# Interleaving the two halves of the attention weights in blocks of 128, and splitting the partial key tile with the rest

## The chip, the cores and the metric

The kernel runs on one core of a Trainium2 chip (trn2). The metric is the device time of one execution in microseconds. Three runs of the kernel before took 261.96, 262.06 and 259.81 us; the median is 261.96.

Engine names in the profile: PE is TensorE (PEld its weight loads), DVE is VectorE, ACT is ScalarE, POOL is GpSimd, SP is SyncE, which here only issues DMAs.

## The reference, cut to what matters

Two batches of 512 tokens with 128 features attend, in eight heads of 128, to 77 media tokens and to themselves, so each query has 512 + 77 = 589 keys. Behind the attention stands a mixture of eight experts and a shared one. The change concerns the attention alone:

```python
kv_input = jnp.concatenate([xn, ln], axis=1)
kv = kv_input @ Wkv + bkv
sim = jnp.einsum('bhid,bhjd->bhij', q, k)          # q scaled by DH ** -0.5
attn = jax.nn.softmax(sim, axis=-1)                # over 589 keys
out = jnp.einsum('bhij,bhjd->bhid', attn, v)
...
x = x + jnp.tanh(g_xattn[0]) * attention(ctx, layernorm(x))
x = x + jnp.tanh(g_ffn[0]) * experts(layernorm(x))
```

Matrix products keep nearly float32 precision on 16-bit operands: each operand is split into a high half and a low half in float16, and a product is three matmuls (high by high, high by low, low by high).

## The kernel before

A **unit** is one head of one batch, 16 in all. A unit has four query tiles of 128 queries. The work on one query tile `t` of unit `u` goes through these stages:

- `scores` (PE): six matmuls write the 589 scores of the tile to one of two PSUM buffers `ps_s`; three cover the 512 token keys, three the 77 media keys.
- `row_maximum` (DVE, L685): copies the scores, scaled by a negative constant, to `w_att` in SBUF and takes the row minimum along, for the shift.
- `exponentials` (ACT, L465): exponentiates the row in place and sums it.
- `row_recip` (DVE, L692 and L694): once for the four tiles, the factors `scaled`.
- `high`: the high half, `halves[.., 0, :]`, 512 columns in float16. Tiles 0, 1 and 2 on POOL (L309), tile 3 on ACT (L471).
- `low` (DVE, L700): the low half, `halves[.., 1, :]`: the weight times its factor less the high half, both read from SBUF.
- `transposed` (SP, L235): a transposing DMA turns the 128 x 1024 halves of the tile into `pt`, keys in partitions.
- `weigh` (PE): twelve matmuls of 128 columns with the values, summed in `ps_o`.

The 77 media keys are not a whole tile of 128 and go another way. After its three `high`, POOL runs `context` for the four tiles of the unit at once: a product with the factors (L317), the cast to the high half (L320) and the difference (L321), each on 4 x 77 = 308 columns, with a wait between them. PE turns the result in eight transposes (`turn_context`, L1028), ACT copies it to `pt_c` (`keep_context`, L478), and PE weighs it in three matmuls.

`w_att` holds the weights of two units, 589 columns for a query tile, four tiles for a unit. Before the attention starts, its first 3072 columns hold the projections Wq, Wk and Wv.

The order on each engine is written out by hand and is held together by counting semaphores. A **turn** handles several units at once: in turn `u`, PE computes the scores of unit `u+2` and weighs unit `u`; DVE takes the maxima of unit `u+2` and makes the low halves of unit `u+1`; ACT exponentiates unit `u+2` and makes the fourth high half of `u+1`; POOL makes three high halves and the context of one unit. On DVE the order in a turn is: reciprocals, maximum 0, maximum 1, low 0, maximum 2, low 1, maximum 3, low 2, low 3, then a piece of other work (in the loop, the low half of a block of expert weights, L708). On PE it is, for each `t`: scores `t`, `weigh` `t`, and after `weigh` 0 the context transposes; `weigh` of the context comes last. Eight turns run in a loop, six are written out with parts of the output, the second layernorm and the routing between them, and two more finish the attention while the first experts start. Among these parts are `ln_factors` and `branch_weights` on POOL, the latter with a power function (L338).

Four waits matter here. `low` waits for the `high` of its tile. SP waits for the `low` of the tile and then issues the DMA. `weigh` waits until the DMA has landed (`landed`). `turn_context` waits for POOL's context (`ctx_split`), and DVE's maximum 0 waits for it too, since it overwrites the weights from which the context is read.

The functions around the change:

Of the kernel before, what the change touches and what calls it, by code (L numbers as in the profile page):

```python
# [22 lines left out]
KEYS = SEQ + CTX  # L23
KT = QT + 1
HI_POOL, HI_ACT = (0, 1, 2), [3]

# [55 lines left out]
def flamingo_layer(nc, d, out):  # L82
    ctx = ExitStack()
    with ctx:
# [42 lines left out]

        w_att = sb("w_att", [P, 2 * QT * KEYS])
        wq_t, wk_t, wv_t = (w_att[:, n * INNER:(n + 1) * INNER] for n in range(3))
# [4 lines left out]
        v_hi, v_lo = sb("v_hi", [P, V_COLS], F16), sb("v_lo", [P, V_COLS], F16)  # L134
        probs = w_att[:, :].rearrange("p (a t k) -> p a t k", a=2, t=QT)
        shift = sb("shift", [P, 2 * QT])
# [3 lines left out]

        halves = sb("halves", [P, 2, QT, 2, SEQ], F16)
        ctx_p = sb("ctx_p", [P, QT, CTX])
        ctx_h = sb("ctx_h", [P, 2, 2, QT, CTX], F16)
        pt = sb("pt", [P, 2, 2 * QT, SEQ], F16)
# [57 lines left out]
        hi_pool, hi_act, lo_done = sem("hi_pool"), sem("hi_act"), sem("lo_done")  # L202
        ctx_split, ctx_turned, ctx_kept = sem("ctx_split"), sem("ctx_turned"), sem("ctx_kept")
        landed = [[sem(f"landed{p}{t}") for t in range(QT)] for p in range(2)]
# [12 lines left out]
        @block.sync  # L217
        def _(sp):
            def token_tiles(a, b):
                return a[b].rearrange("(t p) d -> p t d", p=P)  # L220

            sp.dma_start(x_tok[:, 0:QT, :], token_tiles(d["x"], 0)).then_inc(ld_x[0], 16)
            sp.dma_start(wk_t, d["wk_t"]).then_inc(ld_wk, 16)
            sp.dma_start(wq_t, d["wq_t"]).then_inc(ld_wq, 16)
            sp.dma_start(x_tok[:, QT:, :], token_tiles(d["x"], 1)).then_inc(ld_x[1], 16)
            sp.dma_start(wv_t, d["wv_t"]).then_inc(ld_wv, 16)
            sp.dma_start(wo[:, :, :], d["L0_xattn_Wo"].rearrange("(h e) o -> e h o", e=P)).then_inc(ld_wo, 16)
            sp.dma_start(w_raw[:, W_SLOTS * INTER:], d["w_ffn"]).then_inc(ld_ffn, 16)

            def transposed(u, t, p):  # L230

                sp.wait_ge(lo_done, u * QT + t + 1)
                if u > 1:
                    sp.wait_ge(weighed, (u - 1) * QT + t + 1)
                sp.dma_start_transpose(pt[:, p, :, t * P:(t + 1) * P],  # L235
                                       halves[:, p, t, :, :].rearrange("q a k -> q (a k)")).then_inc(landed[p][t], 16)

            for u in range(UNITS):
                for t in range(QT):
                    transposed(u, t, u % 2)  # L240

            sp.wait_ge(y_added, BRANCHES)
            sp.dma_start(token_tiles(out, 0), xm[:, 0:QT, :]).then_inc(stored, 16)
            for half in range(2):
                t = slice(half * QT // 2, (half + 1) * QT // 2)
                sp.wait_ge(y_added, BATCH * BRANCHES + half)
                sp.dma_start(token_tiles(out, 1)[:, t, :], xm[:, QT + t.start:QT + t.stop, :]).then_inc(stored, 16)
            sp.wait_ge(stored, 16 * 3)
# [3 lines left out]
        def _(pool):  # L252
            pool.memset(zeros[:, :], 0.0).then_inc(zeros_ready, 1)
            pool.memset(ident[:, :], 0.0).then_inc(pool_step, 1)
            pool.memset(ones[:, :], 1.0)
            pool.memset(minus_half[:, :], -0.5)
            pool.memset(euler[:, :], math.e)
# [45 lines left out]
            def high(u, t, p):  # L303

                if t == 0:
                    pool.wait_ge(scaled_ready, u + 1)
                if u > 1:
                    pool.wait_ge(landed[p][t], u // 2 * 16)
                pool.tensor_scalar(halves[:, p, t, 0, :], probs[:, p, t, 0:SEQ], scaled[:, p * QT + t:p * QT + t + 1], 1.0,  # L309
                                   ALU.mult, ALU.mult).then_inc(hi_pool, 1)  # L310

            def context(u, p):

                factors = scaled[:, p * QT:(p + 1) * QT].rearrange("q (t o) -> q t o", o=1).broadcast_to([P, QT, CTX])
                if u:
                    pool.wait_ge(ctx_split, u)
                step(pool.tensor_tensor(ctx_p[:, :, :], probs[:, p, :, SEQ:], factors, ALU.mult))  # L317
                if u > 1:
                    pool.wait_ge(ctx_turned, u - 1)
                step(pool.tensor_copy(ctx_h[:, p, 0, :, :], ctx_p[:, :, :]))  # L320
                pool.tensor_tensor(ctx_h[:, p, 1, :, :], ctx_p[:, :, :], ctx_h[:, p, 0, :, :], ALU.subtract).then_inc(ctx_split, 1)  # L321

# [45 lines left out]
            def turn(u, p):  # L368
                for t in HI_POOL:
                    high(u, t, p)  # L370
                context(u, p)

# [17 lines left out]
        def _(act):  # L390
# [70 lines left out]
            def exponentials(u, t, p):  # L461

                c, e = bass.ds(p * QT + t, 1), w_att[:, bass.ds((p * QT + t) * KEYS, KEYS)]
                act.wait_ge(shift_ready, u * QT + t + 1)
                act.activation(e, e, ACT.Exp, scale=-1.0, bias=shift[:, c], accum_out=denom[:, c]).then_inc(exp_done, 1)  # L465

            def high(u, t, p):
                act.wait_ge(scaled_ready, u + 1)
                if not isinstance(u, int) or u > 1:
                    act.wait_ge(landed[p][t], pair_of(u) * 16)  # L470
                act.activation(halves[:, p, t, 0, :], probs[:, p, t, 0:SEQ], ACT.Copy,  # L471
                               scale=scaled[:, p * QT + t:p * QT + t + 1]).then_inc(hi_act, 1)
# [108 lines left out]
        def _(dve):  # L581
# [97 lines left out]
            def row_maximum(u, t, p, bank):  # L679

                c = bass.ds(p * QT + t, 1)
                dve.wait_ge(scores_ready, u * QT + t + 1)
                if not (isinstance(u, int) and u < 2) and t == 0:
                    dve.wait_ge(ctx_split, u - 1)
                dve.tensor_scalar(w_att[:, bass.ds((p * QT + t) * KEYS, KEYS)], ps_s[bank][:, 0:KEYS], -EXP_SCALE, None,  # L685
                                  ALU.mult, ALU.min, accum_out=shift[:, c]).then_inc(shift_ready, 1)
# [9 lines left out]
            def low(u, t, p):  # L696

                done, order = (hi_pool, HI_POOL) if t in HI_POOL else (hi_act, HI_ACT)
                dve.wait_ge(done, u * len(order) + order.index(t) + 1)
                dve.scalar_tensor_tensor(halves[:, p, t, 1, :], probs[:, p, t, 0:SEQ], scaled[:, p * QT + t:p * QT + t + 1],  # L700
                                         halves[:, p, t, 0, :], ALU.mult, ALU.subtract).then_inc(lo_done, 1)

# [214 lines left out]
        def _(pe):  # L917
# [101 lines left out]
            def turn_context(u, p):  # L1019

                pe.wait_ge(ctx_split, u + 1)
                if not isinstance(u, int) or u > 0:
                    pe.wait_ge(ctx_kept, u)
                dst = ps_t[0][:, :].bitcast(F16)
                for t in range(QT):
                    for a in range(2):
                        at = a * SEQ + t * P
                        last = pe.transpose(dst[0:CTX, at:at + P], ctx_h[:, p, a, t, :], ident_h[:, :])  # L1028
                last.then_inc(ctx_turned, 1)

            def weigh(u, p, t):
# [7 lines left out]
                for k in range(QT) if t < QT else [QT]:  # L1039
# [6 lines left out]
                    if t < QT:  # L1046
                        q = slice(t * P, (t + 1) * P)
                        last = split_product(ps_o[:, bass.ds(dst_at, P)], (v_hi[:, v], v_lo[:, v]),
                                             (pt[:, p, k, q], pt[:, p, QT + k, q]), start=False, stop=False)
                    else:  # L1050
# [185 lines left out]
```

## Time and profile before

| | |
|---|---|
| median of three runs | 261.96 us |
| profiled execution | 259.93 us, span 258.1 us |
| PE busy | 231.7 us, 90% of the span |
| DVE busy | 218.6 us, 85% |
| ACT busy | 163.3 us, 63% |
| POOL busy | 124.9 us, 48% |
| `low`, L700, 64 of them | 55.3 us, mean 885 ns |
| `high` on POOL, L309, 48 of them | 34.8 us, mean 743 ns |
| context on POOL, L317, L320, L321, 16 each | 15.6, 9.1 and 15.6 us |
| granted TensorE clock, mean | 0.987 |

The span runs from the first to the last instruction; the execution's own time is some 1.8 us longer. Busy times of engines overlap, so a column of shares says nothing of what sets the end; for that one follows a stretch in order of time. Up to 47 us the kernel prepares keys, queries and values; the loop of eight turns lies between about 54 and 113 us, the written-out turns follow until about 182 us, and the expert part fills the rest. A mean over a line mixes undisturbed instructions with delayed ones.

### The profile page before, as it was taken

How to read it: one execution, taken by the hardware profiler on the slowest of the kernel's cores; microseconds unless marked ns; L12 is line 12 of the kernel's file. 1: busy time of each engine (PE TensorE's matmuls, PEld its weight loads, DVE VectorE, ACT ScalarE, POOL GpSimd, SP SyncE). 2: the span in 40 equal slices, each digit the busy share in tenths (PEclk: the TensorE clock that was granted, in tenths of full speed). 3: DMA queues.
4: the chain of work that ended last, by engine and by line, in shares of the span. 5: the costliest groups of instructions: out<-in, count | busy, mean ns of one | idle time of the engine just before them, and what ended most of it. 6: DMA issues, size and time to landing. Idle time of an engine off the chain costs nothing.

```text
span 258.1 us, 6634 instructions
## 1 busy us (share of the span) xinstructions
PE 231.7 (90%) x2198; PEld 151.0 (58%) x2198; DVE 218.6 (85%) x503; ACT 163.3 (63%) x305; POOL 124.9 (48%) x172
## 2 busy tenths in 40 slices
PE   7769999699999999994997959979999999999992
PEld 2726344366676776763765737656667566566562
DVE  1899999999999999986697699886598999778785
ACT  1579799477778877757357438745556466565651
POOL 4550000655556775537246756659873950322311
PEclk9999999889999999999899999999999999999999
DMA  6970000198777677884396576879000000100001
GB/s 229 410 330 3 1 1 0 36 129 165 139 134 133 131 143 134 163 152 92 62 127 116 112 136 128 120 127 145 3 1 0 3 0 0 43 1 0 0 0 41
DMA packets 71547, 23.82 MB, mean 92 GB/s; under 512 B 67758, under 2 KB 71015, under 8 KB 71399
## 3 DMA queue, kind: packets, MB, share of 16 engines
q1 hardware_dynamic: 71328, 23.47, 44.3%
q8 instruction: 11, 0.18, 0.3%
q10 hardware_dynamic: 199, 0.09, 0.1%
q14 instruction: 9, 0.07, 0.1%
HBM read 6.26 MB, written 0.52 MB: 26 GB/s over the span
## 4 chain that ended last, share of the span: by engine, by line
PE 42%; DVE 28%; issue 9%; ACT 7%; DMA 6%; POOL 4%; DVEq 1%; SPq 1%; ACTq 0%; POOLq 0%
DVE halves L700 7%; PE ps_o L920 6%; PE ps_s L920 6%; PE ps_s L922 6%; PE ps_s L921 6%; PE ps_o L922 5%; PE ps_o L921 5%; DVE x_tok L863 5%; DMA pt<-halves 5%; ACT g_hi L553 4%; DVE v_lo L840 4%; DVE w_att L685 3%; DVE z L604 2%; PE ps_t L1028 2%; PE ps_t L920 2%
## 5 line engine op out<-in xcount | busy, mean ns | idle before, releaser
L309 POOL TENSOR_SCALAR halves<-w_att,scaled 128x512 f16<-128x512 f32 x48 | 34.8, 743 | 76.1 <-DVE scaled L694 73.8
L465 ACT ACTIVATE w_att<-w_att,shift 128x589 f32<-128x589 f32 (+1 forms) x64 | 50.0, 782 | 28.8 <-DVE w_att L685 28.2
L700 DVE SCALAR_TENSOR_TENSOR halves<-w_att,scaled,halves 128x512 f16<-128x512 f32 x64 | 55.3, 885 | 3.1 <-POOL halves L309 3.1
L685 DVE TENSOR_SCALAR_CACHE_REDUCE w_att<-ps_s 128x589 f32<-128x589 f32 (+1 forms) x64 | 48.9, 766 | 10.5 <-PE ps_s L922 10.1
L920 PE MATMUL ps_o<-pt,v_hi 128*128 128x128 f16 x256 | 48.4, 223 | 6.7 <-DMA pt<-halves 5.8
L921 PE MATMUL ps_o<-pt,v_hi 128*128 128x128 f16 x256 | 48.0, 221 | 0.0
L922 PE MATMUL ps_o<-pt,v_lo 128*128 128x128 f16 x256 | 48.0, 221 | 0.0
L920 PE MATMUL ps_s<-kv_hi,g_hi 128*128 (+2 forms) x128 | 37.9, 297 | 4.2 <-DVE w_att L685 4.2
L921 PE MATMUL ps_s<-kv_lo,g_hi 128*128 (+2 forms) x128 | 37.8, 296 | 0.0
L548 ACT ACTIVATE v_hi<-ps_s 128x512 f32<-128x512 f32 x36 | 21.5, 597 | 22.9 <-PE ps_s L922 22.7
L365 POOL TENSOR_TENSOR g_lo<-v_lo,g_hi 128x512 f16<-128x512 f32 x13 | 15.7, 1211 | 36.7 <-ACT g_hi L553 36.6
L922 PE MATMUL ps_s<-kv_hi,g_lo 128*128 (+2 forms) x128 | 32.0, 296 | 0.0
L920 PEld LDWEIGHTS ps_o<-pt,v_hi 128*128 (+1 forms) x256 | 25.3, 99 | 10.5 <-DMA pt<-halves 7.2
L840 DVE SCALAR_TENSOR_TENSOR v_lo<-ps_s,v_hi 128x512 f32<-128x512 f32 x36 | 23.6, 679 | 6.1 <-ACT v_hi L548 6.1
L920 PE MATMUL ps_s<-qk_hi,w_s 128*128 128x512 f16 x72 | 27.4, 380 | 0.8 <-DVE v_lo L840 0.7
L553 ACT ACTIVATE g_hi<-v_lo 128x512 f16<-128x512 f32 x36 | 22.3, 629 | 8.0 <-DVE v_lo L840 7.7
L921 PE MATMUL ps_s<-qk_lo,w_s 128*128 128x512 f16 x72 | 27.3, 379 | 0.0
L922 PE MATMUL ps_s<-qk_hi,w_s 128*128 128x512 f16 x72 | 27.3, 379 | 0.0
L845 DVE TENSOR_TENSOR g_lo<-v_lo,g_hi 128x512 f16<-128x512 f32 x23 | 20.3, 889 | 7.4 <-ACT g_hi L553 7.0
L921 PEld LDWEIGHTS ps_o<-pt,v_hi 128*128 (+1 forms) x256 | 25.4, 99 | 0.1
L922 PEld LDWEIGHTS ps_o<-pt,v_lo 128*128 (+1 forms) x256 | 25.3, 99 | 0.1
L920 PE MATMUL ps_t<-w_s,g_hi 128*128 (+1 forms) x136 | 23.6, 219 | 0.1
(172 smaller groups left out, 529.1 us busy)
## 6 DMA issues: line engine op xcount, KB each, us to landing
w_s<-in_w_ffn SPq DMA_DIRECT2D x1, 3456.0 KB, 15.5
pt<-halves SPq DMA_TRANSPOSE x64, 3.2
x_tok<-in_x SPq DMA_DIRECT2D x2, 256.0 KB, 4.8
w_att<-in_wk_t SPq DMA_DIRECT2D x1, 512.0 KB, 4.6
w_att<-in_wq_t SPq DMA_DIRECT2D x1, 512.0 KB, 5.6
w_att<-in_wv_t SPq DMA_DIRECT2D x1, 512.0 KB, 6.8
pt<-in_L_xattn_Wo SPq DMA_DIRECT2D x1, 512.0 KB, 7.8
out<-x_tok SPq DMA_DIRECT2D x1, 256.0 KB, 2.6
```

What stands on the lines that cost most here:

```text
L309: pool.tensor_scalar(halves[:, p, t, 0, :], probs[:, p, t, 0:SEQ], scaled[:, p * QT + t:p * QT + t + 1], 1.0, ALU.mult, ALU.mult).then_inc ...
L365: pool.tensor_tensor(h_lo[:, p, 0, :], h_f[:, p, 0, :], h_hi[:, p, 0, :], ALU.subtract).then_inc(h_lo_done[0], 1)
L465: act.activation(e, e, ACT.Exp, scale=-1.0, bias=shift[:, c], accum_out=denom[:, c]).then_inc(exp_done, 1)
L548: act.activation(silu[:, p, i, :], ps_s[i][:, 0:SEQ], ACT.Silu, scale=1.0 / (S_X * S_W)).then_inc(silu_done, 1)
L553: act.activation(h_hi[:, p, i, :], h_f[:, p, i, :], ACT.Copy).then_inc(h_hi_done, 1)
L685: dve.tensor_scalar(w_att[:, bass.ds((p * QT + t) * KEYS, KEYS)], ps_s[bank][:, 0:KEYS], -EXP_SCALE, None, ALU.mult, ALU.min, accum_out=sh ...
L700: dve.scalar_tensor_tensor(halves[:, p, t, 1, :], probs[:, p, t, 0:SEQ], scaled[:, p * QT + t:p * QT + t + 1], halves[:, p, t, 0, :], ALU. ...
L840: dve.scalar_tensor_tensor(h_f[:, p, i, :], ps_s[i][:, SEQ:], S_H / (S_X * S_W), silu[:, p, i, :], ALU.mult, ALU.mult).then_inc(h_done, 1)
L845: dve.tensor_tensor(h_lo[:, p, i, :], h_f[:, p, i, :], h_hi[:, p, i, :], ALU.subtract).then_inc(h_lo_done[i], 1)
L920: pe.matmul(dst, w[0], x[0], start=start, stop=False)
L921: pe.matmul(dst, w[0], x[1], start=False, stop=False)
L922: return pe.matmul(dst, w[1], x[0], start=False, stop=stop)
```

## The change

The halves of a query tile get five blocks of 128 keys for four, and inside each block the high and the low part stand beside each other: `halves` goes from [2, 4, 2, 512] to [2, 4, 5, 2, 128]. The rows of `w_att` are padded from 589 to 640 columns, so that the 77 media keys and 51 unused columns form the fifth block. `high` and `low` then work on 640 columns, media keys included. The `context` function on POOL is gone, with its two buffers and its semaphore `ctx_split`. PE transposes the media block out of `halves` and waits for the last `low` of the unit instead. The DMA takes the first four blocks, and `weigh` picks the rows of `pt` in their new order. `high` waits for an earlier `turn_context`, as that now reads `halves`. DVE's maximum 0 no longer waits. POOL sets the columns of `w_att` from 3072 on to zero at the start.

```diff
+PADDED = KT * P
...
-        w_att = sb("w_att", [P, 2 * QT * KEYS])
+        w_att = sb("w_att", [P, 2 * QT * PADDED])
...
-        probs = w_att[:, :].rearrange("p (a t k) -> p a t k", a=2, t=QT)
+        probs = w_att[:, :].rearrange("p (a t k c) -> p a t k c", a=2, t=QT, k=KT)
...
-        halves = sb("halves", [P, 2, QT, 2, SEQ], F16)
-        ctx_p = sb("ctx_p", [P, QT, CTX])
-        ctx_h = sb("ctx_h", [P, 2, 2, QT, CTX], F16)
+        halves = sb("halves", [P, 2, QT, KT, 2, P], F16)
...
-                                       halves[:, p, t, :, :].rearrange("q a k -> q (a k)")).then_inc(landed[p][t], 16)
+                                       halves[:, p, t, 0:QT, :, :].rearrange("q k a c -> q (k a c)")).then_inc(landed[p][t], 16)
...
+            pool.memset(w_att[:, 3 * INNER:], 0.0)
...
                 if u > 1:
                     pool.wait_ge(landed[p][t], u // 2 * 16)
-                pool.tensor_scalar(halves[:, p, t, 0, :], probs[:, p, t, 0:SEQ], scaled[:, p * QT + t:p * QT + t + 1], 1.0,
+                    pool.wait_ge(ctx_turned, u - 1)
+                pool.tensor_scalar(halves[:, p, t, :, 0, :], probs[:, p, t, :, :], scaled[:, p * QT + t:p * QT + t + 1], 1.0,
                                    ALU.mult, ALU.mult).then_inc(hi_pool, 1)
-
-            def context(u, p):
...
-                context(u, p)
...
-                act.activation(halves[:, p, t, 0, :], probs[:, p, t, 0:SEQ], ACT.Copy,
+                    act.wait_ge(ctx_turned, u - 1)
+                act.activation(halves[:, p, t, :, 0, :], probs[:, p, t, :, :], ACT.Copy,
...
-                if not (isinstance(u, int) and u < 2) and t == 0:
-                    dve.wait_ge(ctx_split, u - 1)
...
-                dve.scalar_tensor_tensor(halves[:, p, t, 1, :], probs[:, p, t, 0:SEQ], scaled[:, p * QT + t:p * QT + t + 1],
-                                         halves[:, p, t, 0, :], ALU.mult, ALU.subtract).then_inc(lo_done, 1)
+                dve.scalar_tensor_tensor(halves[:, p, t, :, 1, :], probs[:, p, t, :, :], scaled[:, p * QT + t:p * QT + t + 1],
+                                         halves[:, p, t, :, 0, :], ALU.mult, ALU.subtract).then_inc(lo_done, 1)
...
-                pe.wait_ge(ctx_split, u + 1)
+                pe.wait_ge(lo_done, u * QT + QT)
...
-                        last = pe.transpose(dst[0:CTX, at:at + P], ctx_h[:, p, a, t, :], ident_h[:, :])
+                        last = pe.transpose(dst[0:CTX, at:at + P], halves[:, p, t, QT, a, 0:CTX], ident_h[:, :])
...
-                                             (pt[:, p, k, q], pt[:, p, QT + k, q]), start=False, stop=False)
+                                             (pt[:, p, 2 * k, q], pt[:, p, 2 * k + 1, q]), start=False, stop=False)
```

## Rows read from the trace of the kernel before

**Rows 1.** The page: busy time, share of the span and instructions of each engine.

```profile
PE 231.7 (90%) x2198; PEld 151.0 (58%) x2198; DVE 218.6 (85%) x503; ACT 163.3 (63%) x305; POOL 124.9 (48%) x172
```

**Rows 2.** Windows: stretch, length, busy us per engine, PE clock, DMA share, GB/s.

```profile
84.80:99.60 14.80, 14.52 (x168) 10.20 (x166) 14.15 (x31) 11.20 (x23) 9.22 (x13) 1.00 0.74 140
113.00:182.00 69.00, 57.46 (x649) 41.33 (x646) 52.62 (x129) 38.09 (x72) 41.04 (x51) 0.98 0.70 118
```

**Rows 3.** Timeline, one loop turn: start, duration (us), engine, line, operation [idle before].

```profile
87.17 0.76 DVE L685 TENSOR_SCALAR_CACHE_REDUCE w_att<-ps_s 128x589 f32<-128x589 f32 x1
...
90.69 0.10 PEld L920 LDWEIGHTS ps_o<-pt,v_hi 128*128 x1 [0.28 <-issue]
...
91.68 0.61 PE L1028 MATMUL ps_t<-ident_h,ctx_h 128*77 128x128 f16 x8
...
93.08 0.77 DVE L685 TENSOR_SCALAR_CACHE_REDUCE w_att<-ps_s 128x589 f32<-128x589 f32 x1 [0.23 <-PE ps_s L922]
...
93.78 0.92 DVE L700 SCALAR_TENSOR_TENSOR halves<-w_att,scaled,halves 128x512 f16<-128x512 f32 x1
94.63 0.76 DVE L685 TENSOR_SCALAR_CACHE_REDUCE w_att<-ps_s 128x589 f32<-128x589 f32 x1
...
96.93 1.40 DVE L700 SCALAR_TENSOR_TENSOR halves<-w_att,scaled,halves 128x512 f16<-128x512 f32 x2
```

**Rows 4.** The transposing DMAs (L235), all 64: from issue to landing.

```profile
DMA to landing us min/median/max: 3.0/3.2/5.0
```

**Rows 5.** Timeline of POOL in that turn.

```profile
92.14 2.03 POOL L309 TENSOR_SCALAR halves<-w_att,scaled 128x512 f16<-128x512 f32 x3 [2.64 <-DVE scaled L694]
94.13 1.14 POOL L317 TENSOR_TENSOR ctx_p<-w_att,scaled 128x308 f32<-128x308 f32 x1
...
95.86 1.09 POOL L321 TENSOR_TENSOR ctx_h<-ctx_p,ctx_h 128x308 f16<-128x308 f32 x1
```

**Rows 6.** Timeline of DVE and of POOL where two instructions start nearly together.

```profile
57.97 1.00 DVE L700 SCALAR_TENSOR_TENSOR halves<-w_att,scaled,halves 128x512 f16<-128x512 f32 x1
57.99 0.44 POOL L320 CAST ctx_h<-ctx_p 128x308 f16<-128x308 f32 x1
...
116.38 2.53 POOL L309 TENSOR_SCALAR halves<-w_att,scaled 128x512 f16<-128x512 f32 x3 [4.52 <-DVE scaled L694]
...
117.60 0.75 DVE L700 SCALAR_TENSOR_TENSOR halves<-w_att,scaled,halves 128x512 f16<-128x512 f32 x1
```

**Rows 7.** Groups by form (count, busy, mean ns), one line's min/median/max, timeline at the start.

```profile
L708 DVE SCALAR_TENSOR_TENSOR w_s<-w_s x8 | 7.6, 945 | 0.0
L612 DVE TENSOR_TENSOR kv_lo<-kv_f,kv_hi 128x512 f16<-128x512 f32 x2 | 1.4, 684 | 0.2 <-ACT kv_hi L410 0.2
...
L309 POOL TENSOR_SCALAR halves<-w_att,scaled x48: 694/695/1193, 47.3 to 171.9; 128x512 f16<-128x512 f32 x48
...
0.72 0.53 POOL L253 MEMSET zeros<- 128x512 f16 x1 [0.29 <-POOLq L1229]
1.30 5.11 PE L927 MATMUL ps_t<-zeros 128*128 128x512 f16 x13 [1.30 <-POOL zeros L253]
5.69 0.20 POOL L278 TENSOR_SCALAR rstd<-mv 128x4 f32<-128x4 f32 x1 [2.89 <-DVE mv L599]
```

**Rows 8.** Timeline of DVE: three of the `low` outside the loop.

```profile
129.33 1.14 DVE L700 SCALAR_TENSOR_TENSOR halves<-w_att,scaled,halves 128x512 f16<-128x512 f32 x1
...
147.19 1.18 DVE L700 SCALAR_TENSOR_TENSOR halves<-w_att,scaled,halves 128x512 f16<-128x512 f32 x1 [2.14 <-POOL halves L309]
...
171.27 4.22 DVE L700 SCALAR_TENSOR_TENSOR halves<-w_att,scaled,halves 128x512 f16<-128x512 f32 x4 [0.83 <-POOL halves L309]
```

**Rows 9.** Timeline of POOL and DVE behind the last `low`.

```profile
176.09 5.44 POOL L338 TENSOR_TENSOR expo<-euler,diff 128x32 f32<-128x32 f32 x1
177.63 1.47 DVE L845 TENSOR_TENSOR g_lo<-v_lo,g_hi 128x512 f16<-128x512 f32 x2
```

More of the change, by code:

```diff
@@ L202, in flamingo_layer @@
         hi_pool, hi_act, lo_done = sem("hi_pool"), sem("hi_act"), sem("lo_done")
-        ctx_split, ctx_turned, ctx_kept = sem("ctx_split"), sem("ctx_turned"), sem("ctx_kept")
+        ctx_turned, ctx_kept = sem("ctx_turned"), sem("ctx_kept")
         landed = [[sem(f"landed{p}{t}") for t in range(QT)] for p in range(2)]
@@ L308, in high @@
                     pool.wait_ge(landed[p][t], u // 2 * 16)
-                pool.tensor_scalar(halves[:, p, t, 0, :], probs[:, p, t, 0:SEQ], scaled[:, p * QT + t:p * QT + t + 1], 1.0,
+                    pool.wait_ge(ctx_turned, u - 1)
+                pool.tensor_scalar(halves[:, p, t, :, 0, :], probs[:, p, t, :, :], scaled[:, p * QT + t:p * QT + t + 1], 1.0,
                                    ALU.mult, ALU.mult).then_inc(hi_pool, 1)
-            def context(u, p):
[L314 to L321, printed above, removed]
             def ln_factors(b):
@@ L461, in exponentials @@
             def exponentials(u, t, p):
-                c, e = bass.ds(p * QT + t, 1), w_att[:, bass.ds((p * QT + t) * KEYS, KEYS)]
+                c, e = bass.ds(p * QT + t, 1), w_att[:, bass.ds((p * QT + t) * PADDED, KEYS)]
                 act.wait_ge(shift_ready, u * QT + t + 1)
@@ L682, in row_maximum @@
                 dve.wait_ge(scores_ready, u * QT + t + 1)
-                if not (isinstance(u, int) and u < 2) and t == 0:
-                    dve.wait_ge(ctx_split, u - 1)
-                dve.tensor_scalar(w_att[:, bass.ds((p * QT + t) * KEYS, KEYS)], ps_s[bank][:, 0:KEYS], -EXP_SCALE, None,
+                dve.tensor_scalar(w_att[:, bass.ds((p * QT + t) * PADDED, KEYS)], ps_s[bank][:, 0:KEYS], -EXP_SCALE, None,
                                   ALU.mult, ALU.min, accum_out=shift[:, c]).then_inc(shift_ready, 1)
```

## The prediction

> **What bounds the kernel now.** I began with the page: PE is busy for 90% of the span and DVE for 85% [rows 1], so the averages leave it open which of the two decides. The windows by stage come next [rows 2]. In the loop over units PE shows 14.52 and DVE 14.15 of 14.80 us; in the six turns written out after it and the last two (113 to 182 us) both have gaps; from 182 us on runs the expert part, which the change does not touch. So it acts on some 135 us.
>
> In the loop I then read one turn in order of time [rows 3]. The first `low` of a turn ends at 87.17 (the next instruction starts there). PE starts loading for the `weigh` of that query tile at 90.69, after 0.28 us idle, 3.52 us later; a transposing DMA lands 3.0 to 5.0 us after its issue, 3.2 in the median [rows 4]. That `weigh` and the wait take until the eight context transposes at 91.68 (0.99), these and the scores of tile 1 until 93.08 (1.40), `row_maximum` of tile 1 until 93.78 (0.70), and the first `low` of the next unit until 94.63 (0.85). 3.52 + 0.99 + 1.40 + 0.70 + 0.85 = 7.46 us, exactly the distance of 87.17 and 94.63. DVE waited 0.23 us for PE inside it and PE waited before `weigh`: neither engine is full. I read it as a **closed ring**: first `low`, SP, DMA, PE, second maximum, first `low`. The idle time before `weigh` is called issue, not DMA, in the trace, so this is an inference; if PE's own instruction supply sets the 3.52, up to 0.3 us (3.52 less the median landing) of slack is in the ring. Eight turns go this way.
>
> **What the ring says about the change.** The first `low` is in the ring with its whole duration; the second to fourth are not. GpSimd works beside it [rows 5]: three `high` from 92.14 (2.03 us for three, steps of 0.67), then the context product, cast and difference, until 96.95.
>
> VectorE and GpSimd hold each other up. A `low` that nothing disturbs takes 0.75 us; the one at 57.97 took 1.00 beside a GpSimd cast of 0.44 that started 0.02 us after it and was not slowed; at 117.60 `low` started some 0.1 us before the third `high` and took 0.75, while the three `high` took 2.53 in place of 2.03 [rows 6]. So one waits for nearly the rest of the other. In the ring the third `high` ran from 93.47 (92.14 + 2 x 0.67) to 94.17, the first `low` began at 93.78, 0.39 us before its end, and was 0.17 us longer than undisturbed: the wait is the overlap less about 0.2. The Trainium skill (SBUF — State Buffer, "SBUF: two separate sides") calls this an exclusive lock, held for a whole instruction, between a VectorE operation with two SBUF inputs and a GpSimd operation that reads SBUF; by that rule the wait would be the whole overlap, 0.2 more than the rows give, and the 3.5 us found for the loop below would be 4.7.
>
> **Costs.** (a) `low` with 640 columns for 512. An instruction of the same form in two blocks with 768 columns takes 945 ns, one with 512 columns 684 [rows 7]: 1.02 ns a column, 0.13 us for 128, so 0.88 busy undisturbed; as a step (start to start, 0.67 in the pair at 96.93 [rows 3]: 1.40 less 0.74) 0.80. 64 of them, 8.4 us of DVE in all, but DVE waits 0.23 us for PE in a turn and loses the waits on the three context operations: the second `low` lost 0.26 [rows 6]. (b) `high` on GpSimd: 695 ns for 512 columns and 0.20 us for 4 [rows 7] give 0.97 ns a column, 0.125 us: 0.82 busy, 0.79 a step. (c) Off GpSimd go 48 instructions, in a turn 95.86 + 1.09 - 94.13 = 2.8 us. None of this is in the ring: GpSimd stands idle for 2.64 us in each turn [rows 5]. (d) ScalarE's fourth `high`: at most the same 0.13, once on the chain (near 119 us), hidden otherwise. (e) The memset at the start writes 2048 columns: 512 narrower ones took 0.53 us [rows 7], so some 2.1 us. GpSimd idles 2.89 us before its first `rstd`; PE's warm-up lasts until 6.41 and covers the identity. Nothing; with the cover gone, 2.1. (f) Waits. PE's context transposes wait for the fourth `low` of their unit. The pair at 96.93 ends at 98.33 and the next transposes come one turn after 91.68, at 99.14: 0.8 us free, hidden; if a `low` blocks, everything behind it moves along with the ring, so the distance stays. What stands behind that wait on PE is the scores of tile 1, a link of the ring. The wait of `high` on the transposes is for a unit two turns back, and DVE's wait on the context goes; both are nothing. SP issues the same 64 DMAs of the same size; only the order of rows in `pt` changes: nothing.
>
> **The ring after it.** Measured from the end of the first `low`, GpSimd started 4.97 us later (87.17 to 92.14). Now three `low` of 0.13 more stand between, and 0.26 of waiting less: 5.11. The third `high` starts two steps later, at 6.69. The next first `low` starts, through DMA and PE, 6.61 us after it here, 6.57 to 6.78 over the seven distances of the loop, 6.65 in the mean. Before, the third `high` had started at 6.30, 0.35 us ahead, and mostly done when `low` came. **Now both start within 0.1 us of each other, with `low` ahead by 0.04 in the mean.** At 57.97 a lead of 0.02 was not enough, at 117.60 one of 0.1 was. Where GpSimd gets in, `low` waits 0.82 - 0.2 = 0.62 us, its step is 1.42 instead of 0.83 (mean of eight, 0.73 to 0.94): 0.59 us in the ring. Where `low` gets in, the step is 0.80, 0.03 us less, and `high` waits, harmlessly. Both keep the same distances for the next turn, so nothing steers away from the collision. I take GpSimd first in six of eight turns, since 0.04 is nearer to 0.02 than to 0.1: 6 x 0.59 - 2 x 0.03 = **+3.5 us**; ends 8 x 0.59 = +4.7 and -0.2, or +1.8 if 0.3 us of slack is in the ring.
>
> **Before and behind the loop** [rows 8]. Unit 0: the longer `high` ahead of the first `low` and the longer wait behind it are given back by the second and third; 0, between -0.2 and +0.5. At 129.33 `low` took 1.14, held by context operations; it and the next gain together 0.4. At 147.19 `low` waited for the first `high`, which is 0.13 longer, blocks 0.6 instead of 0.43, and four `low` before it cost 0.3 on the chain; the second `low` gives 0.3 back: +0.6 around it. The three other turns: +0.4. The last unit's four `low` took 4.22 us fighting with six GpSimd operations; with three longer ones each is held about as much: +0.4. Sum 0 - 0.4 + 0.6 + 0.4 + 0.4 = **+1.0 us**, between -2.4 and +2.
>
> **Forecast: slower.** 3.5 + 1.0 = 4.5 us on the profiled execution's 259.93 (span 258.1 and 1.8 around it): 264.4. That execution lies at the low end of the three runs, 0.8% under their median of 261.96, so against the median it may come out up to 2 us higher. Chance 0.45.
>
> **Rival 1: VectorE gets in first, no change.** The switch point between leads of 0.02 and 0.1 is known no better than that, and 128 columns in five blocks may cost GpSimd more than 0.125, which helps `low`. Then 8 x -0.03 + 1.0: 260.7. Against it: the measured lead is on the short side. It decides from about three turns of eight downwards. Chance 0.37.
>
> **Rival 2: faster.** The waits that the context operations caused in the turns outside the loop stood on the chain: about 0.4 each in six `low`, 1.3 in the last four. If they go and the added columns count only in those ten (1.3), that is -3.7 + 1.3 = -2.4, with the loop -2.6: 257.3. For it: these turns are latency chains through single `low`. Against it: longer `high` take the place of the context operations. Chance 0.11.
>
> **Rival 3: the power function blocks the last unit.** GpSimd's `pow` of 5.44 us starts at 176.09, after the last `low` [rows 9]. Without the context steps it starts near 173.7, under the third and fourth `low`. If it held them until its end, they would end 4.3 us later: 268.7. The rule of the Trainium skill (SBUF — State Buffer, "SBUF: two separate sides") would have it so. Against it: two subtractions with two SBUF inputs took 1.47 us for both inside that `pow`. Chance 0.04; 0.03 is left for what I have not seen, such as a price of the blocks.
>
> **Chances and range.** About 1%, 2.6 us, is what a measurement can tell from no change. Slower by more: 0.45 + 0.04 and part of the rest, 0.51; within: 0.38; faster: 0.11. The range runs from rival 1 with a better outside (259.0) to the forecast with all eight turns, its outside at the upper end and the median's offset (268.0); the likeliest case alone spans 262 to 267.5.
>
> **What would show it.** In the loop, first-`low` busy times: near 1.5 us where GpSimd came first, 0.88 where not; turns of 8.05 or 7.43 us. The second `low` at 0.88 throughout; GpSimd's `high` near 0.82 or, blocked, 1.5. PE idle before the context transposes would mean that the moved wait was underpriced. A loop turn below 7.3 us would overthrow the ring; `low` at 0.75 the price per column.

## The result and the profile after

The changed kernel takes 259.83 us in the median of 20 runs (258.28 to 262.18), the kernel before 261.18 in 20 runs beside it. The ratio is 0.9949 with the interval 0.9924 to 0.9974: faster by half a per cent, some 1.3 us, which is less than the 1% set as the bound of "no change". The forecast was 264.4, slower. The time lies in the range of 259.0 to 268.0; the sign is the other one.

The page, busy times and two groups (count, busy us and mean ns, idle before):

```profile
PE 234.4 (91%) x2198; PEld 153.1 (59%) x2198; DVE 219.7 (85%) x503; ACT 164.3 (64%) x305; POOL 96.9 (37%) x125
...
L310 POOL TENSOR_SCALAR halves<-w_att,scaled 128x640 f16<-128x640 f32 x48 | 44.3, 939 | 106.2 <-DVE scaled L682 106.2
...
L688 DVE SCALAR_TENSOR_TENSOR halves<-w_att,scaled,halves 128x640 f16<-128x640 f32 x64 | 57.7, 923 | 3.6 <-POOL halves L310 3.6
```

GpSimd lost 47 instructions and 28 us [rows 1]; VectorE gained 1.1 us only, as the longer `low` took the place of waits. The same two windows as in [rows 2]:

```profile
84.80:99.60 14.80, 14.79 (x176) 10.49 (x173) 14.73 (x33) 11.58 (x23) 6.08 (x7) 1.00 0.64 144
113.00:182.00 69.00, 58.27 (x621) 41.64 (x618) 52.18 (x128) 39.05 (x72) 28.36 (x33) 0.93 0.59 114
```

VectorE now works through the loop without a gap (14.73 of 14.80 us, before 14.15). The share of the DMA engines fell from 0.74 to 0.64, though they moved no less (144 GB/s against 140). The prediction has no step for this. PE, too, shows 14.79 of 14.80 us (before 14.52). The transposing DMAs, from issue to landing, all 64:

```profile
DMA to landing us min/median/max: 2.7/2.8/4.6
```

Before it was 3.0/3.2/5.0 [rows 4]. The granted clock of 0.93 in the second window, where it was 0.98, is that one execution's: it took 260.38 us, 0.5 more than the profiled one of before. Its loop is the shorter one nonetheless. One turn, VectorE and GpSimd in order of time (start, duration, idle before):

```profile
84.27 0.77 DVE L673 TENSOR_SCALAR_CACHE_REDUCE w_att<-ps_s 128x589 f32<-128x589 f32 x1
...
84.39 2.91 POOL L310 TENSOR_SCALAR halves<-w_att,scaled 128x640 f16<-128x640 f32 x3 [4.36 <-DVE scaled L682]
...
84.96 0.77 DVE L673 TENSOR_SCALAR_CACHE_REDUCE w_att<-ps_s 128x589 f32<-128x589 f32 x1
...
85.65 0.98 DVE L688 SCALAR_TENSOR_TENSOR halves<-w_att,scaled,halves 128x640 f16<-128x640 f32 x1
...
86.55 0.76 DVE L673 TENSOR_SCALAR_CACHE_REDUCE w_att<-ps_s 128x589 f32<-128x589 f32 x1
...
87.24 0.88 DVE L688 SCALAR_TENSOR_TENSOR halves<-w_att,scaled,halves 128x640 f16<-128x640 f32 x1
...
88.73 1.67 DVE L688 SCALAR_TENSOR_TENSOR halves<-w_att,scaled,halves 128x640 f16<-128x640 f32 x2
...
90.32 0.94 DVE L696 SCALAR_TENSOR_TENSOR w_s<-w_s  x1
...
91.52 0.77 DVE L673 TENSOR_SCALAR_CACHE_REDUCE w_att<-ps_s 128x589 f32<-128x589 f32 x1
...
91.65 2.91 POOL L310 TENSOR_SCALAR halves<-w_att,scaled 128x640 f16<-128x640 f32 x3 [4.36 <-DVE scaled L682]
```

Read three things here. The two maxima stand 0.69 us apart with no wait for PE between them (before 0.23 [rows 3]). The first `low` starts at 85.65; the third `high` could start at 84.39 + 2 x 0.79 = 85.97, is 0.32 us behind, and waits: three `high` take 2.91 us, where three undisturbed ones take 2.35 (shown below). The first `low` is held only by the rest of the second `high` (85.18 to 85.98, overlap 0.33) and takes 0.98. GpSimd's starts lie 7.27 us apart over five turns (69.85 to 106.19), before 7.46. PE had no wait before `weigh` in this turn; it loads for it at 89.79, 3.24 us behind the end of the first `low` (86.55), where it was 3.52.

The first turn of the loop is another one:

```profile
54.53 2.34 POOL L310 TENSOR_SCALAR halves<-w_att,scaled 128x640 f16<-128x640 f32 x3 [4.42 <-DVE scaled L682]
...
55.87 0.77 DVE L673 TENSOR_SCALAR_CACHE_REDUCE w_att<-ps_s 128x589 f32<-128x589 f32 x1 [0.68 <-PE ps_s L910]
```

Its next GpSimd start is at 62.58, 8.05 us later, as VectorE waits 0.68 us for PE; from there on the distance is 7.27. Over all eight turns the loop took 60.79 us (GpSimd's starts at 54.53 and 115.32) against 61.59 before (54.79 and 116.38): 0.8 us less, in one execution of each.

### The profile page after: what moved, and what is told of

It is laid out like the page before. It is cut to its first block, busy times and chain, and to the rows that moved or that the text cites. A ratio compares the mean times of both kernels' runs of the same rounds, so it can differ in the third digit from the quotient of the medians.

```text
span 258.6 us, 6603 instructions
## 1 busy us (share of the span) xinstructions
PE 234.4 (91%) x2198; PEld 153.1 (59%) x2198; DVE 219.7 (85%) x503; ACT 164.3 (64%) x305; POOL 96.9 (37%) x125
## 3 DMA queue, kind: packets, MB, share of 16 engines
q1 hardware_dynamic: 71328, 23.47, 38.7%
## 4 chain that ended last, share of the span: by engine, by line
DVE 39%; PE 23%; issue 20%; ACT 8%; POOL 4%; DMA 3%; DVEq 2%; ACTq 0%; POOLq 0%
DVE halves L688 12%; DVE x_tok L851 6%; DVE w_att L673 5%; DVE v_lo L828 4%; ACT g_hi L543 4%; DVE w_s L696 3%; POOL halves L310 3%; PE ps_s L908 3%; PE ps_s L910 3%; PE ps_s L909 3%; DVE z L594 2%; PE ps_o L908 2%; PE ps_o L909 2%; PE ps_o L910 2%; DMA pt<-halves 2%
## 5 line engine op out<-in xcount | busy, mean ns | idle before, releaser
L310 POOL TENSOR_SCALAR halves<-w_att,scaled 128x640 f16<-128x640 f32 x48 | 44.3, 939 | 106.2 <-DVE scaled L682 106.2
L688 DVE SCALAR_TENSOR_TENSOR halves<-w_att,scaled,halves 128x640 f16<-128x640 f32 x64 | 57.7, 923 | 3.6 <-POOL halves L310 3.6
L908 PE MATMUL ps_o<-pt,v_hi 128*128 128x128 f16 x256 | 49.4, 225 | 3.3 <-DMA pt<-halves 3.3
L909 PE MATMUL ps_o<-pt,v_hi 128*128 128x128 f16 x256 | 49.0, 224 | 0.0
L910 PE MATMUL ps_o<-pt,v_lo 128*128 128x128 f16 x256 | 48.9, 224 | 0.0
L908 PEld LDWEIGHTS ps_o<-pt,v_hi 128*128 (+1 forms) x256 | 25.7, 101 | 6.2 <-DMA pt<-halves 4.4
L909 PEld LDWEIGHTS ps_o<-pt,v_hi 128*128 (+1 forms) x256 | 25.8, 101 | 0.2
```

Of the source, the lines that this page charges most:

```text
L310: pool.tensor_scalar(halves[:, p, t, :, 0, :], probs[:, p, t, :, :], scaled[:, p * QT + t:p * QT + t + 1], 1.0, ALU.mult, ALU.mult).then_i ...
L688: dve.scalar_tensor_tensor(halves[:, p, t, :, 1, :], probs[:, p, t, :, :], scaled[:, p * QT + t:p * QT + t + 1], halves[:, p, t, :, 0, :], ...
L908: pe.matmul(dst, w[0], x[0], start=start, stop=False)
L909: pe.matmul(dst, w[0], x[1], start=False, stop=False)
L910: return pe.matmul(dst, w[1], x[0], start=False, stop=stop)
```

## The experiments

The question became: what shortened the landing, and is that what turned the sign? Two tiles take part in the transposing DMA, its source `halves` and its target `pt`. Nobody placed them: `w_att` grew from 18848 to 20480 bytes a partition and two context tiles went, and with that the start of `halves` in the compiled program went from byte 142752 of a partition (160 above a multiple of 256) to 144384 (a multiple of 256), that of `pt` from 162848 (32 above) to 164864 (a multiple).

**The places alone, in both kernels.** 8 columns more for `w_att` move everything behind it by 32 bytes and change nothing else.

```diff
-        w_att = sb("w_att", [P, 2 * QT * PADDED])
+        w_att = sb("w_att", [P, 2 * QT * PADDED + 8])
```

> The kernel before with w_att 32 bytes longer in each partition and nothing else; halves and pt, which started at 32 bytes past a multiple of 64, now start on one, as they do in the kernel after. Theory A (the place of halves and pt in SBUF makes the transposing DMA faster): median landing falls from 3.2 to about 2.8 us, the ring of first low, DMA, PE and second maximum gets 0.4 us shorter, the loop turn falls from 7.46 to about 7.1 us, where VectorE is full, and the kernel gets 2 to 5 us faster (ratio 0.98 to 0.99). Rival B (the order of blocks in halves makes it faster): landing stays 3.2, turn 7.46, ratio 1.00.

> The kernel after with w_att 32 bytes longer in each partition, so halves and pt start 32 bytes past a multiple of 64, as before. Theory A: landing goes back to 3.2 us, the ring binds again at about 7.4 us or, as the first low and the third high then start together, up to 8.05 us; 1.5 to 5 us slower than the kernel after (ratio to the kernel before 1.00 to 1.02). Rival B: landing stays 2.8, turn 7.27, ratio 0.995.

The kernel before with it: 261.63 us, ratio 1.0020 (0.9988 to 1.0052), landing still 3.0/3.2; `halves` was then 192 bytes above a multiple of 256. So a multiple of 64 is not enough. The changed kernel with it, `halves` 32 bytes above: **267.1 us, ratio 1.0222 (1.0187 to 1.0257)**. 32 bytes cost the changed kernel 2.7%. One turn of it, VectorE, GpSimd and the start of `weigh` on PE in order of time:

```profile
87.30 0.10 PEld L908 LDWEIGHTS ps_o<-pt,v_hi 128*128 x1 [0.79 <-issue]
87.31 0.23 PE L908 MATMUL ps_o<-pt,v_hi 128*128 128x128 f16 x1 [0.66 <-DMA pt<-halves]
...
88.69 2.35 POOL L310 TENSOR_SCALAR halves<-w_att,scaled 128x640 f16<-128x640 f32 x3 [5.70 <-DVE scaled L682]
...
89.81 0.77 DVE L673 TENSOR_SCALAR_CACHE_REDUCE w_att<-ps_s 128x589 f32<-128x589 f32 x1 [0.46 <-PE ps_s L910]
...
90.50 1.21 DVE L688 SCALAR_TENSOR_TENSOR halves<-w_att,scaled,halves 128x640 f16<-128x640 f32 x1
...
91.64 0.76 DVE L673 TENSOR_SCALAR_CACHE_REDUCE w_att<-ps_s 128x589 f32<-128x589 f32 x1
...
92.33 0.87 DVE L688 SCALAR_TENSOR_TENSOR halves<-w_att,scaled,halves 128x640 f16<-128x640 f32 x1
...
96.74 0.80 POOL L310 TENSOR_SCALAR halves<-w_att,scaled 128x640 f16<-128x640 f32 x1 [5.69 <-DVE scaled L682]
```

Its landings:

```profile
DMA to landing us min/median/max: 3.1/3.3/5.0
```

This is the ring that the prediction described, with the turn that it gave (96.74 - 88.69 = 8.05). GpSimd's three `high` run undisturbed (2.35), the third from 90.27, 0.23 us ahead of the first `low`, which is held: 1.21. VectorE waits 0.46 for PE, and PE waits before `weigh`: 0.79 in its weight loads, where the trace gives no cause, 0.66 in its matmuls, which it puts down to the DMA. But the 0.59 us more than before are made up otherwise than forecast. From the end of the first `low` (83.59) to `weigh` 3.71 us against 3.52; to the context transposes (88.41) 1.11 against 0.99; to the second maximum 1.40 as before; that one 0.69; the first `low` as a step 1.14 against 0.85. So in this turn the collision gave half of it, 0.29, and the way through DMA and PE the rest, 0.19 + 0.12 - 0.01. The parts differ from turn to turn (the next first `low` takes 1.32), the 8.05 us hardly do.

The link of 3.71 or 3.52 us goes with the landing of the DMA behind the first `low`, taken by itself. In six turns of the loop each, that DMA lands in 3.0 to 3.1 us in the kernel before and 2.7 to 2.8 in the changed one; `weigh` starts loading 3.47 to 3.58 us behind the end of `low` in the first, 3.17 to 3.24 in the second. In the shifted kernel it is 3.2 to 3.3 and 3.61 to 3.76 (seven turns). The link is 0.4 to 0.6 us longer than the landing in all three, so the DMA sets it, and not PE's own instruction supply. The prediction had this as an inference.

**The order of the columns alone, and the context operations alone.** The kernel before with its four full key tiles interleaved, and the kernel before whose GpSimd leaves the three context operations out and so gives another output than the reference. (Of the first the diff shows the new layout alone; `high`, `low`, the DMA and `weigh` follow it.)

```diff
-        halves = sb("halves", [P, 2, QT, 2, SEQ], F16)
+        halves = sb("halves", [P, 2, QT, QT, 2, P], F16)
...
-                step(pool.tensor_tensor(ctx_p[:, :, :], probs[:, p, :, SEQ:], factors, ALU.mult))
...
-                step(pool.tensor_copy(ctx_h[:, p, 0, :, :], ctx_p[:, :, :]))
-                pool.tensor_tensor(ctx_h[:, p, 1, :, :], ctx_p[:, :, :], ctx_h[:, p, 0, :, :], ALU.subtract).then_inc(ctx_split, 1)
+                pool.memset(ctx_h[:, p, :, :, 0:1], 0.0).then_inc(ctx_split, 1)
```

> The kernel before with the halves interleaved in blocks of 128 for the 512 whole keys alone; the context stays on GpSimd and no buffer moves. Theory A: landing 3.2 us, turn 7.46, ratio 1.00. Rival B (the block order is what speeds up the DMA): landing 2.8, turn near 7.1, ratio 0.98 to 0.99.

> The kernel before without GpSimd's context product, cast and difference (left out; the media weights are zero, so the output is not the reference's); a memset of 16 columns in their place signals the same semaphore. It measures what the relief of the shared port alone is worth. If the ring through the DMA binds the loop, the turn stays near 7.4 us (first low is not beside those operations), and only the turns outside the loop gain: 1 to 3 us (ratio 0.99 to 0.995). If VectorE's own time bound it, the second low's 0.26 us would come off each turn: 2 us in the loop beside that (ratio 0.98).

Interleaved: 261.32, ratio 1.0005 (0.9975 to 1.0035), landing 3.2, turn 7.46. The blocks cost nothing and bring nothing. Without the context operations: 259.09, ratio 0.9893 (0.9856 to 0.9930), 2.8 us less, but not in the loop:

```profile
84.51 0.77 DVE L684 TENSOR_SCALAR_CACHE_REDUCE w_att<-ps_s 128x589 f32<-128x589 f32 x1
...
84.56 2.03 POOL L310 TENSOR_SCALAR halves<-w_att,scaled 128x512 f16<-128x512 f32 x3 [5.40 <-DVE scaled L693]
...
85.98 0.77 DVE L684 TENSOR_SCALAR_CACHE_REDUCE w_att<-ps_s 128x589 f32<-128x589 f32 x1 [0.69 <-PE ps_s L921]
...
86.68 0.75 DVE L699 SCALAR_TENSOR_TENSOR halves<-w_att,scaled,halves 128x512 f16<-128x512 f32 x1
...
92.19 1.36 POOL L310 TENSOR_SCALAR halves<-w_att,scaled 128x512 f16<-128x512 f32 x2 [5.51 <-DVE scaled L693]
```

The turns are 7.63 and 7.48 us long (the next start is 99.67), with the first and second `low` undisturbed: what VectorE won it waits for PE (0.69). The kernel before is held by the ring, not by VectorE's work, as predicted. One thing does not fit: the first `low` in the ring is shorter and the turn is not. The DMA behind it lands in 3.3 us in each turn here, 0.2 to 0.3 later than in the kernel before, with its source in the same place; why, no run shows. The gain lies before and behind the loop; that is what rival 2 had seen, and it is real, 2.8 us, as long as no longer `low` and `high` take the place of the operations.

**Source or target.** The kernel before with `w_att` widened by 24 columns (`halves` on a multiple of 256, `pt` 128 above one), by 56 (the other way round), and by 24 with a gap of 32 columns ahead of `pt` (both).

```diff
-        w_att = sb("w_att", [P, 2 * QT * KEYS])
+        w_att = sb("w_att", [P, 2 * QT * KEYS + 24])
...
+        gap = sb("gap", [P, 32])
         pt = sb("pt", [P, 2, 2 * QT, SEQ], F16)
```

> The kernel before with only the DMA's source halves at a multiple of 256 bytes; pt at 128 modulo 256. If the source decides: landing 2.7 to 2.8, ratio as with both. If the target decides or both are needed: 3.2 and 1.00.

> The kernel before with only the DMA's target pt at a multiple of 256 bytes; halves at 128 modulo 256. If the source decides: landing 3.2, ratio 1.00. If the target decides: 2.7 to 2.8, ratio as with both.

> The kernel before with halves and pt moved so that both start at a multiple of 256 bytes, as they do in the kernel after (there at 0 modulo 512 each; before, halves at 160 and pt at 32 modulo 256); no instruction changes. Theory A2 (a start of the DMA's source or target at a multiple of 256 bytes is what makes the transposing DMA land 0.4 us earlier; 32 bytes more, as tried, was no such start): landing 2.7 to 2.8 us; the ring through the DMA falls to some 7.05 us, VectorE's own 7.1 us bind the loop; 2 to 4 us faster than before (ratio 0.985 to 0.993). Rival B2 (the length of a row of halves, 2560 bytes for 2048, or something else of the change makes it): landing 3.2, turn 7.46, ratio 1.00.

The landings with the source aligned alone:

```profile
DMA to landing us min/median/max: 2.7/2.7/4.6
```

With the target aligned alone:

```profile
DMA to landing us min/median/max: 3.0/3.2/4.7
```

The source decides. The page's part on the DMA queues says it too: 71328 packets and 23.47 MB in every kernel, and they took 38.5% of the 16 engines' span with the source aligned, 43.6% with the target (44.3% in the kernel before, 38.7% in the changed one). The times: source alone 0.9966 (0.9923 to 1.0008), target alone 1.0022 (0.9981 to 1.0063), both 0.9954 (0.9915 to 0.9992). The Trainium skill (DMA: Bandwidth & Descriptors, "How a descriptor splits into AXI transactions") says that a transaction has to start on a multiple of 256 bytes, and that one which doesn't is begun at the multiple below, with unused bytes fetched. As to when it costs, the runs agree: 2.7 to 2.8 us at 0 above a multiple, 3.2 to 3.3 at 32, 128, 160 and 192. As to how much, they do not follow the unused bytes: by these, an estimate from that section of the Trainium skill, 32 above would cost a fifth of what 160 above costs, and it cost as much (3.3 and 3.2). One more transaction a piece would fit, but how the transposing DMA cuts its rows no run shows.

With both aligned, however, the loop did not get faster:

```profile
85.36 2.02 POOL L310 TENSOR_SCALAR halves<-w_att,scaled 128x512 f16<-128x512 f32 x3 [2.47 <-DVE scaled L695]
...
86.00 0.77 DVE L686 TENSOR_SCALAR_CACHE_REDUCE w_att<-ps_s 128x589 f32<-128x589 f32 x1
...
86.69 1.23 DVE L701 SCALAR_TENSOR_TENSOR halves<-w_att,scaled,halves 128x512 f16<-128x512 f32 x1
...
87.35 1.14 POOL L318 TENSOR_TENSOR ctx_p<-w_att,scaled 128x308 f32<-128x308 f32 x1
...
88.54 1.00 DVE L701 SCALAR_TENSOR_TENSOR halves<-w_att,scaled,halves 128x512 f16<-128x512 f32 x1
```

Turn 7.45 (the next `high` starts at 92.81; with the source alone aligned 7.46), VectorE without a wait. Freed of PE it comes to its first `low` at 86.69, just when the third `high` starts (85.36 + 1.34 = 86.70), loses against it and takes 1.23. The ring has opened and the collision has filled the place. The expectation that the loop would gain missed; the 1.2 us of this kernel (0.2 to 2.2) lie outside the loop.

**Which engine sets the turn.** One more VectorE operation (128x128, 0.21 us, 0.14 as a step) behind the fourth `low` in either kernel, or between the second maximum and the first `low`, in the ring, in the kernel before. One profiled execution each, without an interval.

```diff
                 low(u + 1, 3, q)
+                dve.tensor_scalar(spare[:, :], ones[:, :], 2.0, None, ALU.mult)
                 between(3)
```

> The kernel after with one more VectorE instruction in each turn (ones times two into a spare tile, 128x128, some 0.2 us) behind the fourth low. If VectorE's own time sets the loop of the kernel after, the turn grows by the whole 0.2 us, from 7.27 to about 7.47. If a ring through the DMA still set it, VectorE would show a wait for PE and the turn would stay.

> The same instruction behind the fourth low, outside the ring: the turn stays 7.46 and VectorE's wait for PE shrinks by 0.14 (a GpSimd start that is 0.14 later may lengthen the first low by as much of the third high). In the kernel after, where VectorE was full, the turn grew from 7.27 to 7.41.

> The kernel before with one more VectorE instruction in each turn (ones times two into a spare tile, 0.14 us a step as measured in the kernel after), between the second maximum and the first low. Ring theory: it is a link of the ring, the turn grows by the whole 0.14 (less what the later low saves at the third high, at most 0.17), though VectorE waits 0.2 to 0.3 us for PE in each turn. Rival (PE's instruction supply sets the turn): it vanishes in VectorE's wait and the turn stays 7.46.

In the changed kernel (262.99 us):

```profile
72.39 2.35 POOL L311 TENSOR_SCALAR halves<-w_att,scaled 128x640 f16<-128x640 f32 x3 [4.50 <-DVE scaled L683]
...
74.00 1.42 DVE L689 SCALAR_TENSOR_TENSOR halves<-w_att,scaled,halves 128x640 f16<-128x640 f32 x1
...
80.57 2.91 POOL L311 TENSOR_SCALAR halves<-w_att,scaled 128x640 f16<-128x640 f32 x3 [5.83 <-DVE scaled L683]
...
87.98 2.91 POOL L311 TENSOR_SCALAR halves<-w_att,scaled 128x640 f16<-128x640 f32 x3 [4.50 <-DVE scaled L683]
...
95.39 2.92 POOL L311 TENSOR_SCALAR halves<-w_att,scaled 128x640 f16<-128x640 f32 x3 [4.49 <-DVE scaled L683]
...
102.80 0.80 POOL L311 TENSOR_SCALAR halves<-w_att,scaled 128x640 f16<-128x640 f32 x1 [4.50 <-DVE scaled L683]
```

From 80.57 on the turns are 7.41 us, exactly 0.14 more than 7.27: VectorE has no slack in the changed kernel. The turn before them took 8.18: in it the third `high` (from 72.39 + 2 x 0.79 = 73.97) started 0.03 us ahead of the first `low`, which took 1.42. So the collision of the forecast exists in the changed kernel too, with its DMA as fast as it is, once `low` comes 0.3 us later.

VectorE is not alone at this limit. The ring of the changed kernel, read from its own trace, is 3.24 + 1.09 + 1.40 + 0.70 + 0.84 = 7.27 us (86.55 to 93.82). In it VectorE could have begun the second maximum at 92.22 (91.52 + 0.70), PE's last matmul of these scores ends at 92.25, and the maximum starts at 92.28: ring and VectorE stand level.

In the kernel before the operation outside the ring (264.94 us) should have cost nothing by the ring alone, as VectorE had 0.23 us of slack. The turn went to 7.58 (the second of the loop to 8.30, with 0.62 us of waiting for PE): GpSimd's start moved back with the operation, and the first `low` overlapped more with the third `high` (1.06 us in the mean of seven, before 0.88). The operation in the ring (268.41 us) made the turn 8.22, 0.76 more and five times its own 0.14:

```profile
90.07 0.49 DVE L717 TENSOR_SCALAR spare<-ones 128x128 f32<-128x128 f32 x1
...
90.45 0.70 POOL L318 TENSOR_TENSOR ctx_p<-w_att,scaled 128x308 f32<-128x308 f32 x1
...
90.48 1.22 DVE L701 SCALAR_TENSOR_TENSOR halves<-w_att,scaled,halves 128x512 f16<-128x512 f32 x1
```

It was itself held by the third `high` (0.49 for 0.21), and `low`, pushed back, started 0.03 us behind the context product and took 1.22. The step of the operation is 0.41, `low` lost 0.29 more: 0.70 of the 0.76. So no addition to this loop can be priced by its own length; what counts is also whom it then meets.

**A version to beat both.** The factor `scaled` computed on GpSimd ahead of its first `high`, which takes 0.24 us from VectorE's turn (from the reciprocal to the first maximum 0.09 us where it was 0.33); in the changed kernel, and in the kernel before with both tiles aligned.

```diff
-                dve.wait_ge(recip_done, u + 1)
-                dve.tensor_scalar(scaled[:, c], recip[:, c], S_P, None, ALU.mult).then_inc(scaled_ready, 1)
...
+                    pool.wait_ge(recip_done, u + 1)
+                    pool.tensor_scalar(scaled[:, c], recip[:, c], S_P, None, ALU.mult).then_inc(scaled_ready, 1)
```

> The kernel after with the second of the two small factor instructions (reciprocal times 2 to the 14th, 0.2 us a step) moved from VectorE to GpSimd, ahead of its first high. If VectorE's own time sets the loop of the kernel after, the turn falls from 7.27 to 7.05 to 7.1, where the ring with the aligned DMA stands; 1.5 to 2.5 us faster than the kernel after (ratio to before 0.985 to 0.99).

> The kernel before with halves and pt at multiples of 256 bytes and the same small instruction on GpSimd. The third high then starts about 0.1 us behind the first low and not 0.06 ahead of it as in the run with the alignment alone: if who starts first decides, the first low falls from 1.2 to 0.75 us and the turn from 7.45 to about 7.0 to 7.1 (ratio 0.985); if GpSimd still gets in first, the turn stays near 7.25 (0.99).

Neither did. Ratio 1.0004 (0.9961 to 1.0046) for the first; one turn of it:

```profile
85.15 0.22 POOL L308 TENSOR_SCALAR scaled<-recip 128x4 f32<-128x4 f32 x1 [4.15 <-PE ps_t L1018]
...
85.46 2.91 POOL L313 TENSOR_SCALAR halves<-w_att,scaled 128x640 f16<-128x640 f32 x3
...
85.92 0.77 DVE L676 TENSOR_SCALAR_CACHE_REDUCE w_att<-ps_s 128x589 f32<-128x589 f32 x1 [0.20 <-PE ps_s L912]
...
86.62 1.09 DVE L690 SCALAR_TENSOR_TENSOR halves<-w_att,scaled,halves 128x640 f16<-128x640 f32 x1
```

The first `low` starts 1.16 us behind GpSimd's first `high`, where it was 1.26, so it meets more of the second `high` (until 87.05, overlap 0.43) and takes 1.09, and VectorE waits for PE again. The ring has closed, at 7.38: it was level with VectorE, and its first `low` grew by 0.11. The second kernel came to 1.0012 (0.9976 to 1.0049), turn 7.39: its first `low` fell to 1.02, but the second rose to 1.16 and the pair to 1.74, beside the context operations.

## Why the prediction was wrong, step by step

**What failed: the sentence on the DMAs under (f)**, "SP issues the same 64 DMAs of the same size; only the order of rows in `pt` changes: nothing". Count and size are the same, and the order costs nothing (the interleaved kernel), but the change also moved the source to a multiple of 256 bytes, and the landing went from 3.2 to 2.8 us in the median. The link of 3.52 us in the ring is then 3.24 (3.21 in the kernel with both aligned, 87.85 to 91.06). Term by term the ring goes from 7.46 to 7.27: 0.28 less in that link, 0.10 more from `weigh` to the context transposes, 0.01 less in the first `low`. VectorE's own work from one first maximum to the next is 7.25 (84.27 to 91.52), so it is full as well. The 0.10, which the shifted kernel has too (0.12), is a second term that was priced at nothing; its cause stays open.

**The start distance followed from it.** The forecast had `low` ahead of the third `high` by 0.04 us. Its 6.65 us came through DMA and PE; with VectorE as the bound the two maxima follow each other at once and `low` starts 1.26 us behind GpSimd's first `high` where it was 1.64 [rows 3, 5], 0.32 of it at the second maximum, which no longer waits for PE, 0.05 ahead of the first one. The lead was 0.32, VectorE got in first (six times between 69.85 and 106.19 the three `high` took 2.91), and the +3.5 us became -0.19 a turn, 1.5 us less by eight such turns. The profiled executions show 0.8 less, as the first turn took 8.05. Without the alignment `low` was 0.23 behind, the collision came, and the total was 267.1: the forecast's mechanism and its sign belong to the changed kernel at another address. There too it missed in size: that the turn was 8.05 as forecast is luck, a collision of 0.29 us instead of 0.59 and 0.3 from DMA and PE, which had been priced at nothing. Of the 0.78 us a turn between the two addresses the link through the DMA has 0.47 (3.71 against 3.24), the collision 0.30 (1.14 against 0.84).

**What held.** `low` costs 0.88 and steps 0.80, `high` 0.80 for 0.82 forecast. The loss of an overlap is the overlap less about 0.2 us: 0.33 gave 0.10, 0.43 gave 0.21, and 0.57 (90.50 to 91.07 in the shifted kernel) gave 0.33. The second `low` is at 0.88 throughout. The memset (1.81 us for 2.1) was hidden: GpSimd still idled 0.95 us before `rstd`. The moved wait of PE has some 0.5 us left (pair ended 90.40, transposes 90.88) where 0.8 was given.

**Outside the loop** +1.0 was forecast. The shifted kernel has 5.8 us more in all (4.9 to 6.7) and 8 x 0.59 = 4.7 in the loop: +1.1. The alignment alone, in the kernel before, brought 1.2 there, which would leave -0.1 for the changed kernel. Its -1.3 less the loop's -0.8 to -1.5 leaves -0.5 to +0.2. These are differences of medians, with about 1 us of uncertainty each; they fit together, but which of the turns outside gives how much is not settled. The two traces cannot settle it: between the same two of GpSimd's starts outside the loop the changed kernel took 11.87 us at a granted clock of 0.71 and the kernel before 10.84 at 0.84, between two others 9.05 at 0.82 and 7.19 at 1.00 (1.00 is 2.4 GHz; the lower figures mix it with 1.2).

**The rivals.** Rival 1 (VectorE first) came true in its order but not in its turn: 7.27 instead of 7.43, since it kept the link of 3.52. Rival 2 had the gain of the vanished context operations right (2.8 us alone), and it was spent on longer operations. Rival 3 fell:

```profile
171.79 2.91 POOL L310 TENSOR_SCALAR halves<-w_att,scaled 128x640 f16<-128x640 f32 x3 [7.06 <-DVE scaled L682]
...
172.63 4.34 DVE L688 SCALAR_TENSOR_TENSOR halves<-w_att,scaled,halves 128x640 f16<-128x640 f32 x4 [0.93 <-POOL halves L310]
...
174.67 6.00 POOL L328 TENSOR_TENSOR expo<-euler,diff 128x32 f32<-128x32 f32 x1
```

`pow` ran from 174.67 to 180.67, and the four `low` ended at 176.97, taking 4.34 us against 4.22 [rows 8]. The Trainium skill (SBUF — State Buffer, "SBUF: two separate sides") has the one that starts first keep the ports for its whole instruction; for `pow` the trace does not bear that out. The test "a loop turn below 7.3 us would overthrow the ring" was met with 7.27. It does not overthrow the ring: one link of it became shorter, and VectorE's own work now stands level with it. That the ring bound the kernel before is shown by the one without the context operations (undisturbed `low`, VectorE waiting 0.69 us, and no shorter turn) and by the operation in the ring, which did not vanish in VectorE's wait.

## What to carry to other kernels

When a change resizes or removes a tile, write down where every later tile comes to start, as one of the costs of the change; a DMA whose source comes onto or off a multiple of 256 bytes can outweigh the edit. When a turn is a closed chain, work out also what the next bound is without it: here VectorE's 7.25 us stood 0.2 below the ring's 7.46, so that 0.2 was all that a faster link could bring. And where two engines hold each other up, redo the start times for every case of the sum, since a lead of 0.3 us or a lag of 0.2 decided 0.30 of the 0.78 us a turn between 0.5% faster and 2.2% slower.

## What the runs showed of the hardware

The start of the source of a transposing DMA in SBUF: on a multiple of 256 bytes 128x1024 f16 landed in 2.7 to 2.8 us in the median, at 32, 128, 160 or 192 bytes above one in 3.2 to 3.3; the start of the target made no difference (3.2 at a multiple, 2.7 at 128 above). A plain VectorE operation with one tensor input, 0.21 us by itself, took 0.49 beside GpSimd's `high`, so the mutual hold is not confined to VectorE operations with two inputs. GpSimd's `pow` took 5.44 us before and 6.00 after, in the changed kernel with the last two `low` beside it.
